# Two table lookups of tile 0 by one-hot matmuls, and the last two weight quads scaled by VectorE

### What is the reference?

```python
e = jnp.stack([tbl_0[ids[:, 0]], ..., tbl_25[ids[:, 25]]], axis=1)        # (2048, 26, 32)
x1 = jnp.einsum('bik,bjk,hij->bhk', e, e, W1) + b1[None, :, None]         # W1 (128, 26, 26)
x2 = jnp.einsum('bik,bjk,hij->bhk', x1, e, W2) + b2[None, :, None]        # W2 (128, 128, 26)
z = jnp.sum(jnp.concatenate([x1, x2], axis=1), axis=-1)                   # (2048, 256)
h = jnp.concatenate([z, dense_ctx], axis=1)
h = jnp.maximum(h @ W_top1 + b_top1, 0.0)
h = jnp.maximum(h @ W_top2 + b_top2, 0.0)
y = h @ W_top3                                                            # (2048, 1)
```

### What was edited?

Fields 1 and 5 of tile 0 are looked up by one-hot matmuls too, and are no longer gathered there. Their ids are loaded on their own early on, VectorE makes their one-hot columns ahead of `less_part(0)`, and TensorE does the 16 lookup matmuls between quads 5 and 6. Quads 6 and 7 of the weights go to banks 4 and 5 instead of 0 and 1, and VectorE scales them, slab by slab, behind tile 0's last products; the scaling of quads 4 and 5 moves from before the last group's transpose to behind it. ScalarE fills the block-diagonal operand of tile 0 in one go. The row numbers are copied to PSUM earlier, and the loads of tile 2's lookup ids and of the top weights are issued only after the first one-hot is ready.

```diff
-        W_BANKS = (2, 3, 4, 5, 0, 1)
-        V_AHEAD = range(len(W_BANKS))
-        V_DVE = (4, 5)
+        W_BANKS = (2, 3, 4, 5, 0, 1, 4, 5)
+        V_AHEAD = range(6)
+        V_DVE = (4, 5, 6, 7)
...
+FIRST = (1, 5)
+        one_hot0 = sb("first_one_hot", [LR, chunks_of(FIRST[-1])[-1] + 1, P], BF16)
...  (SyncE)
-            sp.dma_start(rows_sb[:], rows).then_inc(s_dload, 16)
+            sp.dma_start(rows_sb[:], rows).then_inc(s_rowload, 16)
+            sp.dma_start(ids_sb[0][:, 0:len(FIRST), :], ids_lookup[0:1, 0:len(FIRST)].broadcast_to([P, len(FIRST), P])
+                         ).then_inc(s_ids0, 16)
...
             load_lookup_ids(1, 1)
+            sp.wait_ge(s_hot0, 1)
             load_lookup_ids(2, 0)
...  (GpSimd)
-                    for f in range(lo, hi) if every else gathered(lo, hi):
+                    for f in (f for f in range(lo, hi) if f not in FIRST) if every else gathered(lo, hi):
...  (TensorE)
+            def lookup_first():
+                pe.wait_ge(s_cast, 6)
+                pe.wait_ge(s_hot0, 1)
+                for f in FIRST:
+                    for c in chunks_of(f):
+                        mm = pe.matmul(looked_up[f], one_hot0[:, c, :],
+                                       table_parts[:, c].rearrange("p s k -> p (s k)"),
+                                       start=(c == chunks_of(f)[0]), stop=(c == chunks_of(f)[-1]))
+                mm.then_inc(s_look0, 1)
...
             for i in range(QUADS):
-                if i >= len(W_BANKS):
-                    v_scaled(pe, i - len(W_BANKS))
+                if i == 6:
+                    lookup_first()
+                if i >= 6:
+                    v_scaled(pe, i - 4)
                 turned_terms(i)
-            for e, mine in enumerate((V_ACT, V_DVE)):
-                pe.wait_ge(s_v[e], len(mine))
+            for i in (3, 5):
+                v_scaled(pe, i)
             for o in range(OCT):
                 rows0_sums(0, 0, 0, (o,))
                 rows1_sums(0, 0, 0, (o,))
-            pe.wait_ge(s_cast, 6)
+            v_scaled(pe, 7)
             lookup(1, first=True)
...  (ScalarE)
+                if i == V1_ACT[-3]:
+                    act.wait_ge(s_rowload, 16)
+                    act.activation(row_bank, rows_sb[:], ACT.Copy).then_inc(s_rows, 1)
...
-            act.activation(row_bank, rows_sb[:], ACT.Copy).then_inc(s_rows, 1)
...
-            fill_blockdiag(0, 0, first=True, groups=range(2))
-            scale_quad(6)
-            scale_quad(7)
-            fill_blockdiag(0, 0, first=True, groups=(2,))
+            fill_blockdiag(0, 0, first=True)
...  (VectorE, in group_operands, of which the first half is now group_turned)
+                elif lo == C:
+                    dve.wait_ge(s_look0, 1)
+                    for f in FIRST:
+                        ins = dve.tensor_reduce(E[u][:, f * K:(f + 1) * K],
+                                                looked_up[f].rearrange("p (s k) -> p k s", k=K),
+                                                mybir.AxisListType.X, ALU.add)
+                    ins.then_inc(s_lrow0, 1)
+                    dve.wait_ge(s_lrow0, 1)
...  (VectorE, scale_quad)
+                if i >= 6:
+                    for n, s in enumerate(SLABS[4 * i:4 * i + 4]):
+                        ins = dve.tensor_scalar(V[:, s, :], bank[:, W_BANKS[i], n * H:(n + 1) * H], scale_sb[:, s:s + 1],
+                                                None, ALU.mult)
+                    ins.then_inc(s_v[1], 1)
+                    return
...
+            dve.wait_ge(s_rows, 1)
+            dve.wait_ge(s_ids0, 16)
+            m, n = len(FIRST), LOOKUP[FIRST[0]] // LR
+            dve.tensor_tensor(one_hot0[:].rearrange("p (f c) b -> p f c b", f=m),
+                              ids_sb[0][0:LR, 0:m, :].unsqueeze(2).broadcast_to([LR, m, n, P]),
+                              row_bank[:, 0:n].unsqueeze(1).unsqueeze(3).broadcast_to([LR, m, n, P]),
+                              ALU.is_equal).then_inc(s_hot0, 1)
             less_part(0)
             group_operands(0, 0, 0)
             less_part(1)
             group_operands(0, 0, 1)
             dve.wait_ge(s_cload, 16 * 4)
-            for i in V_DVE:
-                scale_quad(i)
-            group_operands(0, 0, 2, first=True)
+            group_turned(0, 0, 2, first=True)
+            scale_quad(4)
+            scale_quad(5)
+            group_products(0, 0, 2)
+            scale_quad(6)
+            scale_quad(7)
             dve.wait_ge(s_vt, QUADS)
```

More of the change, by code:

```diff
@@ L163 @@
 RUN = (1, 2, 3, 4, 5)
+FIRST = (1, 5)
+assert tuple(LOOKUP)[:2] == FIRST and set(FIRST) < set(RUN) and len({LOOKUP[f] for f in FIRST}) == 1
 assert all(C <= f < X for f in LOOKUP) and set(RUN) < set(LOOKUP)
@@ L295, in dlrm_program @@
         s_hot = sem("one_hot_ready")
+        s_hot0 = sem("first_one_hot_ready")
+        s_ids0 = sem("first_lookup_ids_loaded")
+        s_look0 = sem("first_lookup_ready")
+        s_lrow0 = sem("first_lookup_rows_copied")
+        s_rowload = sem("row_numbers_loaded")
         s_look = sem("lookup_ready")
@@ L545, in quad @@
             def quad(i):
-                return [(s, bank[:, W_BANKS[i % len(W_BANKS)], n * H:(n + 1) * H])
+                return [(s, bank[:, W_BANKS[i], n * H:(n + 1) * H])
                         for n, s in enumerate(SLABS[4 * i:4 * i + 4])]
             def own_terms(i):
-                v1_copied(pe, F - len(W_BANKS) + i)
+                v1_copied(pe, F - 6 + i)
                 j = SLABS[4 * i] - S_1 - 1
@@ L765, in round_parts @@
                 if n == 0:
-                    act.wait_ge(s_dload, 16 * (3 + NL))
+                    act.wait_ge(s_dload, 16 * (2 + NL))
                 else:
@@ L794, in scale_quad @@
                 for n, s in enumerate(SLABS[4 * i:4 * i + 4]):
-                    ins = act.activation(V[:, s, :], bank[:, W_BANKS[i % len(W_BANKS)], n * H:(n + 1) * H], ACT.Copy,
+                    ins = act.activation(V[:, s, :], bank[:, W_BANKS[i], n * H:(n + 1) * H], ACT.Copy,
                                          scale=scale_sb[:, s:s + 1])
@@ L831, in copy_rows1, with fill_blockdiag @@
                                        ACT.Copy).then_inc(s_e1[k], 1)
-            def fill_blockdiag(g, u, first=False, groups=range(3)):
+            def fill_blockdiag(g, u, first=False):
                 act.wait_ge(s_p1[u], HALVES * g + FREE)
@@ L837, in fill_blockdiag @@
                     act.wait_ge(s_one, u + 1)
-                for n in groups:
-                    lo, hi = ARRIVAL[n]
+                for n, (lo, hi) in enumerate(ARRIVAL):
                     act.wait_ge(s_et[u], 3 * g + n + 1 + FREE)
@@ L844, in fill_blockdiag @@
                                              ACT.Copy)
-                if n == 2:
-                    ins.then_inc(s_q0[u], 1)
+                ins.then_inc(s_q0[u], 1)
             def copy_z(t, u):
@@ L981, in lookup_columns, with group_turned @@
                     one_hot_columns(g, u, size)
-            def group_operands(g, u, n, first=False):
+            def group_turned(g, u, n, first=False):
                 lo, hi = ARRIVAL[n]
@@ L998, in group_operands @@
                     dve.wait_ge(s_lrow, 2 * g + u)
-                extra = NL if u == 0 and lo == C else 0
+                elif lo == C:
[6 more added lines that the diff above has]
+                    dve.wait_ge(s_lrow0, 1)
+                extra = NL - len(FIRST) if u == 0 and lo == C else 0
                 dve.wait_ge(s_emb[u][n], 16 * (len(gathered(lo, hi)) * (g + 1) + extra))
@@ L1003, in group_operands, with group_products @@
                               E[u][:, lo * K:hi * K].rearrange("p (i k) -> p i k", k=K)).then_inc(s_et[u], 1)
+            def group_products(g, u, n):
+                lo, hi = ARRIVAL[n]
                 dve.wait_ge(s_et[u], 3 * g + n + 1 + FREE)
@@ L1023, in group_operands @@
                     ins.then_inc(s_q1[u], 1)
+            def group_operands(g, u, n, first=False):
+                group_turned(g, u, n, first)
+                group_products(g, u, n)
             def weight_h2(e, cols):
@@ L1081, in scale_quad @@
                 s = SLABS[4 * i]
+                if i >= 6:
[4 more added lines that the diff above has]
+                    return
                 dve.tensor_tensor(V[:, s:s + 4, :],
-                                  bank[:, W_BANKS[i % len(W_BANKS)], 0:4 * H].rearrange("p (s h) -> p s h", h=H),
+                                  bank[:, W_BANKS[i], 0:4 * H].rearrange("p (s h) -> p s h", h=H),
                                   scale_sb[:, s:s + 4].unsqueeze(2).broadcast_to([P, 4, H]), ALU.mult).then_inc(s_v[1], 1)
@@ L1101, in _ @@
             dve.wait_ge(s_cload, 16 * 4)
-            for i in V_DVE:
-                scale_quad(i)
-            group_operands(0, 0, 2, first=True)
+            group_turned(0, 0, 2, first=True)
[4 more added lines that the diff above has]
+            scale_quad(7)
```

(1 more changed line is left out.)

### What does the profiler show before the change?

The page is one execution under the profiler, slowest core; times in us unless marked ns, Lnnn a source line. Parts: engine busy times, 40 slices in busy tenths (PEclk is TensorE's granted clock), DMA queues, the critical chain, the costliest instruction groups (busy, mean ns, idle before and its releaser), DMA issues.

```text
span 465.5 us, 11498 instructions
## 1 busy us (share of the span) xinstructions
PE 449.9 (97%) x4496; PEld 430.8 (93%) x4496; DVE 319.8 (69%) x438; ACT 306.9 (66%) x797; POOL 316.8 (68%) x330
## 2 busy tenths in 40 slices
PE   5997999979999999999999999999999999999997
PEld 4877999969999999999999999999999999999996
DVE  4559979594959496877969495949688695946000
ACT  4679477657667675858576666768585766677552
POOL 5777777777777777777777777777777777770000
PEclk9999799989999999999999999999999999999999
DMA  9831021201212020201111020202010121000000
GB/s 208 222 81 30 13 56 15 56 13 18 51 16 56 13 54 14 54 14 30 38 19 47 13 55 13 54 13 54 13 51 16 21 47 16 17 14 11 1 9 0
DMA packets 27223, 17.85 MB, mean 38 GB/s; under 512 B 11497, under 2 KB 24896, under 8 KB 27200
## 3 DMA queue, kind: packets, MB, share of 16 engines
q1 hardware_dynamic: 14544, 11.97, 9.5%
q0 software_dynamic: 10432, 5.36, 8.1%
q10 hardware_dynamic: 2224, 0.21, 0.4%
HBM read 15.71 MB, written 0.01 MB: 34 GB/s over the span
## 4 chain that ended last, share of the span: by engine, by line
PE 78%; POOL 13%; issue 4%; DVE 2%; DMA 1%; ACT 1%; ACTq 0%; POOLq 0%
PE bank L599 22%; PE bank L630 22%; PE bank L585 13%; POOL embedding_sb L513 13%; PE bank L613 7%; PE bank L658 6%; PE bank L648 3%; PE bank L649 3%; PE bank L666 1%; PE bank L650 1%; DMA idx_all_sb<-ids 1%; DVE products_sb L1017 1%; DVE products_sb L1010 0%; DMA embedding_sb<-tbl,idx_all_sb 0%; ACT blockdiag_sb L843 0%
## 5 line engine op out<-in xcount | busy, mean ns | idle before, releaser
L513 POOL DMA_INDIRECT embedding_sb<-tbl,idx_all_sb x326 | 316.6, 971 | 102.6 <-issue 99.0
L630 PE MATMUL bank<-sums_sb,shared_sb 128*128 128x128 f32 x1024 | 118.2, 276 | 0.0
L630 PEld LDWEIGHTS bank<-sums_sb,shared_sb 128*128 128x128 f32 x1024 | 115.6, 192 | 2.6 <-issue 2.6
L970 DVE TENSOR_TENSOR one_hot_sb<-lookup_ids_sb,bank 125x2048 bf16<-125x2048 int32 (+1 forms) x30 | 115.2, 3880 | 0.0
L828 ACT ACTIVATE sums_sb<-bank 128x432 f32<-128x432 f32 x128 | 67.9, 530 | 52.1 <-PE bank L599 50.0
L599 PE MATMUL bank<-blockdiag_sb,products_sb 128*128 128x108 f32 x512 | 67.5, 287 | 0.0
L599 PE MATMUL bank<-blockdiag_sb,shared_sb 128*128 128x108 f32 x512 | 64.5, 279 | 0.0
L599 PEld LDWEIGHTS bank<-blockdiag_sb,products_sb 128*128 128x128 f32 x512 | 62.7, 200 | 0.0
L599 PEld LDWEIGHTS bank<-blockdiag_sb,shared_sb 128*128 128x128 f32 x512 | 59.7, 192 | 0.0
L1002 DVE STREAM_TRANSPOSE shared_sb<-embedding_sb 128x256 f32<-128x256 f32 (+1 forms) x24 | 17.0, 708 | 49.8 <-DMA embedding_sb<-tbl,idx_all_sb 48.9
L585 PEld LDWEIGHTS bank<-blockdiag_sb,products_sb 128*80 128x80 f32 x512 | 41.8, 157 | 8.7 <-issue 7.1
(11 more groups left out here) (92 smaller groups left out, 487.7 us busy)
## 6 DMA issues: line engine op xcount, KB each, us to landing
lookup_ids_sb<-ids_lookup SPq DMA_DIRECT2D x15, 384.0 KB, 3.6
embedding_sb<-tbl,idx_all_sb POOLq DMA_INDIRECT x326, 2.4
w_top_sb<-w_top_in SPq DMA_DIRECT2D x2, 512.0 KB, 7.9
sums_sb<-gram_sb SPq DMA_DIRECT2D x64, 16.0 KB
sums_sb<-w2t SPq DMA_DIRECT2D x1, 640.0 KB
blockdiag_sb<-tbl SPq DMA_DIRECT2D x4, 156.2 KB
sums_sb<-w2t SPq DMA_DIRECT2D x1, 512.0 KB, 7.3
sums_sb<-gram_sb SPq DMA_DIRECT2D x32, 8.0 KB
```

Of the source, the lines that this page charges most:

```text
L513: pool.indirect_dma_start(out=E[u][:, f * K:(f + 1) * K], out_offset=None, in_=tables[f], in_offset=bass.IndirectOffsetOnAxis(ap=idx_all[: ...
L630: mm = pe.matmul(z, V[rows, s, :], T[rows, s, COLS[u]], start=n in (0, Z2_SLABS), stop=n in (Z2_SLABS - 1, NS - 1))
L970: dve.tensor_tensor(one_hot[:, c:c + m * n, :].rearrange("p (f c) b -> p f c b", f=m), ids_sb[u][0:LR, i:i + m, :].unsqueeze(2).broadcast_ ...
```

### How long did it take before?

| What | Value |
|---|---|
| Median of 3 runs (lowest, highest) | 468.77 us (468.41, 469.72) |
| The profiled execution's own time; its span | 467.3 us; 465.5 us |
| Busy: TensorE, VectorE, ScalarE, GpSimd | 97%, 69%, 66%, 68% |
| Mean busy time of one gather on GpSimd | 0.97 us, with 0.30 us of issue before it in the chain |
| TensorE's idle time before `rows0_sums`, ended by the block-diagonal fill | 6.7 us in 2 waits, the longest 3.6 us |
| Granted clock, 47.5 to 53 us | 0.50 |
| Granted clock, 98 to 100 and 100 to 102 us | 0.63 and 0.52 |
| Granted clock, 57 to 92 us | 1.00 |

### Did it help?

Change in run time: -0.64%.

The changed kernel takes 465.47 us (median of 22 runs, 464.43 to 469.76). The kernel before, run beside it, takes 469.52 us (22 runs, 466.75 to 471.5). The ratio is 0.9936, with a 95% interval of 0.992 to 0.9953: about 3.0 us gained. The medians lie 4.05 us apart; the ratio, which has the interval, is what the text goes by.

What follows compares the result with a forecast made beforehand. Tile 2 was taken as set by GpSimd's gathers, with TensorE bounding from tile 3 on. Gains of 0.5 + 1.4 = 1.9 us, or 2.5 up to 3.9 without half-rate loss, led to 466.2 us, between 464.8 and 467.9.

Steps and rivals of the forecast that it cites:

- ScalarE's two scalings held up tile 0: Before tile 0's first sums: ScalarE scaling quads 6 and 7 delays the block-diagonal fill; moving them starts tile 0 near 45.4, not 47.49.
- little of this survives: At tile 1: VectorE's added work lets tile 1 start only near 71.7 us instead of 72.28, despite tile 0's earlier start.
- The extra work: On VectorE before tile 1's operands: two reduces and eight scalings, about 2.1 us more.
- TensorE would wait there some 4 us: Before tile 1's sums: TensorE waits some 4 us and may pay up to 3.2 us at half rate.
- two gathers fewer bring tile 2's operands 2.5 us forward: On GpSimd, whose chain sets tile 2: two gathers fewer bring its operands from 96.95 to 94.45 us.
- The top weights' load: Sent behind the first one-hot, it could slow tile 0's gathers and use up the GpSimd gain, giving 469.8 us; slower 0.06.
- two cases for tile 2: TensorE ends tile 1 at 93.3 us without half-rate loss, gaining 2.5 to 3.9 us, or at 96.5 with it, gaining 1.9.
- the second: With half-rate loss at tile 1, tile 2 starts at 96.5 us without a wait or half rate of its own: 1.9 us gained.
- the 1.9 predicted: Gain through tile 2 when tile 1 runs at half rate: 0.5 us earlier start plus 1.4 us of half rate avoided.
- two terms: At tile 2: 0.5 us from its earlier start and 1.4 us from its own half rate avoided.
- The 1.4: At tile 2's first octet: 1.4 us of half rate behind the wait, which would go.

Runs made afterwards that it cites:

- the first four experiments: Weight quads only (466.79 us); lookups only (464.78 us); changed kernel with 38 fill matmuls before tile 1 (466.07 us); kernel before with 25 before tile 2 (469.64 us).

### Why the prediction held, and which of its steps missed

The prediction was 466.2 us from 468.77, a gain of 2.6 us; measured were 465.47 us and a ratio of 0.9936, 3.0 us.

The main cause of the gain: TensorE no longer stands 3.07 us before tile 2's sums, and the half rate that followed this wait is gone. From tile 2's start to tile 3's the two traces differ by 1.70 us, of 1.84 us in all. The waits before sums are 1.13 us shorter together, but about as much goes into the lookup matmuls (0.7 us) and a later beginning of TensorE's work on the weights (0.45 us).

The wait went from both sides. With two gathers less on GpSimd, whose stream of gathers sets when tile 2's operands are ready, the last fill for tile 2 ended at 95.17 us instead of 96.81. And TensorE, which had waited 4.64 us and run at half clock at tile 1, was free for tile 2 only at 96.81 us instead of 93.88. Either part alone takes this wait below 1 us, with full clock behind it. With the two lookups alone, and the weight quads as before, it was 0.96 us, tile 2 started at 95.01 us instead of 96.95, and the kernel took 464.78 us, a ratio of 0.9911 (0.9884 to 0.9938). With the weight quads alone it was 0.89 us, and the kernel took 466.79 us, ratio 0.9966 (0.9943 to 0.9988). So the lookups are the larger part. The parts do not add: 0.9 and 0.3 per cent alone, 0.6 together, since in the changed kernel TensorE came to tile 2 some 1.6 us after its operands.

- That ScalarE's two scalings held up tile 0, and that moving them would start it near 45.4 us at full clock: held, 45.98 us instead of 47.49, at a granted clock of 1.00 from 46 to 54 us. But the lookups are part of it. With the quads alone the wait was 2.16 instead of 0.94 us, 0.7 us of the difference since the lookup matmuls were not there to fill it, and half clock followed.
- That little of this survives, because VectorE, with more work, delivers tile 1's operands: held, and was sized too small. The extra work was put at 2.1 us; VectorE was 2.78 us later (a memset at 48.98 instead of 46.20 us). The two reduces and eight scalings took 2.55 us, and 0.47 us was there before them (tile 0's first transpose at 31.53 instead of 31.06 us), which the prediction left out. The prediction had the second transpose of tile 1 at 61.6 us and tile 1 at 71.7; measured were 62.16 and 72.22, against 62.18 and 72.28 before. Next to nothing was gained by tile 1.
- That TensorE would wait there some 4 us and pay up to 3.2 us at half rate: held, 4.64 us and 3.2 us. With 4.4 us of idle work put into that wait, tile 1 started at the same 72.22 us at full clock and tile 2 at 95.11 instead of 96.81 us. The rate at tile 1 is what the changed kernel still loses.
- That two gathers fewer bring tile 2's operands 2.5 us forward: a term mis-sized. VectorE's second transpose of tile 2, which waits for the gathered rows, moved from 86.99 to 85.33 us, 1.66 us. Counted alike, GpSimd's 60th operation began at 82.27 us before and at 82.83 after, 0.56 us later. The pair of traces is an unlucky one. In the four traces of kernels with tile 0's 26 gathers the 60th operation began between 82.27 and 83.19 us, in the four with 24 between 82.68 and 83.74. The transpose came at 87.5 us on average in the first four and at 85.4 in the others, 2.1 us earlier. The top weights' load, now behind the first one-hot, does fill the DMA engines from 28 to 36 us (share 0.99 instead of 0.30), but the latest of the first four, 83.19 us, is that of the quads alone, where the load stands in its old place. So the load is not shown to cost anything.
- Of its two cases for tile 2, the second came: TensorE at tile 2 at 96.81 us (96.5 predicted), no wait, no half rate. That the profile gained 1.84 us, as good as the 1.9 predicted, is luck: two terms missed against each other. Tile 2 started 0.14 us earlier where 0.5 was predicted, and the half rate behind its wait was worth 1.70 us where 1.4 was predicted. The 1.4 was read from tile 2's first octet alone (4.32 us instead of 2.95), but half rate went on behind it, to about 102 us.
- The step it lacked: it sized the half rate from one execution. That execution of the kernel before had a mean granted clock of 0.989; the 30 runs beside the first four experiments had 0.9863 on average, from 0.982 to 0.989. The changed kernel's 22 runs had 0.9912. The difference of 0.0049 over the span is, as an estimate, 2.3 us, of 3.0 measured, where the two traces show 1.7. Runs of equal mean clock lie closer: at 0.989 the kernel before took 468.45 us on average (13 runs) and the changed one 467.83 (six). So most of the measured gain is TensorE at full clock, and only the smaller part is shorter waits. That this rate is worth time by itself is shown at the other end: 12 matmuls of no use in the wait of 3.07 us before tile 2, in the kernel before, made it 467.17 us instead of 469.55, ratio 0.9956, with the clock at 0.9924.

The granted clock was 0.50 in the half-rate stretches, 1.2 of 2.4 GHz. In the profiled executions each of them came behind a wait of 2.16 us or more, and the clock was 1.00 behind the waits of 0.89 to 1.29 us. Waits of 3.64 and 4.64 us cost 3.2 us each at half rate, one of 3.91 us cost 2.4, those of 2.16, 3.07 and 3.28 us 1.7 each. The Trainium skill's page "TensorE: Matmul & The Clock Gate" (What's actually happening) has just these two levels, idle and busy, and adds that how many matmuls run at the lower one at the start of a kernel varies from run to run. The traces agree: TensorE's first matmuls, the same in all eight kernels, ran at half pace until about 10 us in some executions and until about 12.6 us in others.

What stays open: whether the weight quads cost something on top of the lookups. In the profiles tile 3 starts 1.74 us later with both (122.17 against 120.43 us), but 1.5 us of this is that half rate cost 3.2 us in one execution and 1.7 in the other, and the ratios 0.9936 and 0.9911 have overlapping intervals. Open is also whether the lookups make TensorE's beginning later: it began to turn the slabs between 28.26 and 28.51 us in the four traces without them, and between 28.65 and 29.81 in the four with them.

### What carries over to other kernels?

Removing a wait early in this pipeline only moved it to the next point where another engine set the pace: follow the chain over three stages before counting it, and ask which stage's operands are set by the slowest stream (here the gathers, 1.24 us each). A TensorE wait of two to five microseconds cost itself here and 1.7 to 3.2 us of half rate behind it, so it is worth counting both when a wait is shortened or moved. Where runs of one kernel spread by several microseconds, compare their mean granted clocks before trusting the difference of two single traces. And time a half-rate stretch from the start of one tile to the start of the next: the first octet alone showed 1.4 of 1.7 us.

### What did the runs show of the hardware that was not expected?

- In the changed kernel the spread of the runs goes with TensorE's clock: 14 runs with a mean clock of 0.993 took 464.43 to 465.94 us, six with 0.989 took 467.55 to 468.35, and two with 0.985 took 468.51 and 469.76. In the kernel before it hardly does: of its 30 runs four with 0.982 took 467.29 to 471.40 us, and 13 with 0.989 took 466.65 to 470.42. With the long wait filled by 38 matmuls all runs had 1.0 and lay within 1.35 us.
- Half rate followed a wait of only 2.16 us (granted clock 0.50 from 48 to 50 us with the quads alone), and did not follow waits of 0.89 to 1.29 us in the profiled executions.
- The granted clock of the profile does not show the slow beginning. In the trace of before it is 1.00 from 7 to 9 us, where a pair of 128x208 matmuls took 0.98 us; from 10 us on the same pair took 0.55. With the lookups alone this lasted until 12.6 us. So a part of the spread does not show in the mean clock. TensorE's lines, of before and then with the lookups alone:

```profile
8.11 0.98 PE L541 MATMUL bank<-w_sym_sb,sums_sb 128*128 128x208 f32 x2
...
10.08 0.56 PE L541 MATMUL bank<-w_sym_sb,sums_sb 128*128 128x208 f32 x2
```

```profile
11.78 0.97 PE L552 MATMUL bank<-w_sym_sb,sums_sb 128*128 128x208 f32 x2
...
12.77 0.55 PE L552 MATMUL bank<-w_sym_sb,sums_sb 128*128 128x208 f32 x2
```

- A matmul of 128x128 fp32 operands is two records and took 0.228 us (8.65 us for 38), twice what was assumed when the first fills were sized.
